# Multiplying the block scales back on VectorE instead of GpSimd in a quantised feed-forward

### Which function is being tuned?

```python
def block_qdq_weight(w, block=BLOCK, bits=WBITS):
    out_f, in_f = w.shape
    wb = w.reshape(out_f, in_f // block, block)
    qmax = 2 ** (bits - 1) - 1
    scale = jnp.maximum(jnp.max(jnp.abs(wb), axis=-1, keepdims=True) / qmax, 1e-12)
    wq = jnp.clip(jnp.round(wb / scale), -qmax - 1, qmax) * scale
    return _ste(w, wq.reshape(out_f, in_f))
...
wg = block_qdq_weight(w_gate)
wu = block_qdq_weight(w_up)
wd = block_qdq_weight(w_down)
xq = act_qdq(x)
up = act_qdq(jnp.einsum('bsh,ih->bsi', xq, wu))
gate = act_qdq(jnp.einsum('bsh,ih->bsi', xq, wg))
sig = fixed_qdq(jax.nn.sigmoid(gate), sigmoid_scale)
gate = act_qdq(gate * sig)
o = act_qdq(gate * up)
return jnp.einsum('bsi,hi->bsh', o, wd)
```

### Which lines change?

The rounding is split: one operation on VectorE adds the constant, and a second one takes it off and multiplies by the broadcast scales. GpSimd's product, and its wait for the rounding, go away; its other work in this layer stays.

```diff
@@ block_scales
     dve.tensor_tensor(blocks, blocks, inv.unsqueeze(2).to_broadcast([P, n, BLOCK]), ALU.mult).then_inc(s.scaled, 1)
     dve.wait_ge(s.scaled, k + 1)
-    dve.tensor_scalar(raw, raw, ROUND, -ROUND, ALU.add, ALU.add).then_inc(s.rounded, 1)
-
-
-def scale_back(pool, s, W, raw, k, slot):
-    blocks = raw.rearrange("p u (b k) -> p (u b) k", k=BLOCK)
-    n = blocks.shape[1]
-    pool.wait_ge(s.rounded, k + 1)
-    pool.tensor_tensor(blocks, blocks, W.scale[:, slot, 0:n].unsqueeze(2).to_broadcast([P, n, BLOCK]),
-                       ALU.mult).then_inc(s.wq_ready, 1)
+    dve.tensor_scalar(raw, raw, ROUND, None, ALU.add).then_inc(s.rounded, 1)
+    dve.wait_ge(s.rounded, k + 1)
+    dve.scalar_tensor_tensor(out=blocks, in0=blocks, scalar=-ROUND, in1=scale.unsqueeze(2).to_broadcast([P, n, BLOCK]),
+                             op0=ALU.add, op1=ALU.mult).then_inc(s.wq_ready, 1)
@@ ffn2_stage, GpSimd
                 factors(0, NB - 1, 1)
-                scale_back(pool, s, W, weights[:, slots_of(0), :], 0, 0)
                 factors(NB - 1, NB, 3)
...
-                for k in range(1, FIRST_DOWN + 2):
-                    scale_back(pool, s, W, weights[:, slots_of(k), :], k, k % 2)
-                    if k == FIRST_DOWN // 2:
-                        pool.wait_ge(L3.bias_loaded, 16)
-                        pool.tensor_tensor(L3.bias_product[:], L3.bias[:, 0, :], L3.bias[:, 1, :],
-                                           ALU.mult).then_inc(L3.product_made, 1)
+                pool.wait_ge(L3.bias_loaded, 16)
+                pool.tensor_tensor(L3.bias_product[:], L3.bias[:, 0, :], L3.bias[:, 1, :],
+                                   ALU.mult).then_inc(L3.product_made, 1)
@@ ffn2_stage, GpSimd, the block of the down product
-            for k in range(FIRST_DOWN + 2, BATCHES):
-                scale_back(pool, s, W, weights[:, slots_of(k), :], k, k % 2)
             seam_factors(pool, M, n6, 0, 4)
```

### What does the profiler show before the change?

How to read it: one execution, slowest core, us unless ns; L and a number is a source line. 1 busy time by engine, 2 the same in 40 slices (tenths; PEclk the granted TensorE clock), 3 DMA queues, 4 the chain that set the end, 5 groups by cost and what they waited for, 6 DMA issues and landing times. The chain is left out here.

```text
span 2343.6 us, 34939 instructions
## 1 busy us (share of the span) xinstructions
PE 2165.3 (92%) x12134; PEld 1809.8 (77%) x12134; DVE 1533.4 (65%) x3119; ACT 1129.1 (48%) x3304; POOL 333.4 (14%) x439
## 2 busy tenths in 40 slices
PE   6999999999999999999899999999999789899933
PEld 5888888888878887888788888888888567647720
DVE  6666666666754346668556456556556788897699
ACT  5665655555532224665245355345354334765443
POOL 1222222222210000000011011011011011001100
PEclk9999999999999999999999999999999899998966
DMA  4100110010031100000001001001021000011000
GB/s 163 46 19 28 46 46 19 28 46 19 1 113 54 36 27 1 1 27 28 36 28 37 19 28 37 19 28 37 19 91 37 10 27 5 36 36 39 1 1 36
DMA packets 26741, 79.33 MB, mean 34 GB/s; under 512 B 3552, under 2 KB 9440, under 8 KB 21216
## 3 DMA queue, kind: packets, MB, share of 16 engines
q1 hardware_dynamic: 26592, 77.31, 9.6%
HBM read 75.20 MB, written 2.10 MB: 33 GB/s over the span
## 5 line engine op out<-in xcount | busy, mean ns | idle before, releaser
L57 PE MATMUL banks<-m_nT_hi,o_wide_hi 128*128 128x256 f32 (+1 forms) x800 | 263.8, 330 | 1.4 <-DVE m_nT_lo L365 1.4
L58 PE MATMUL banks<-m_nT_lo,o_wide_hi 128*128 128x256 f32 (+1 forms) x800 | 256.8, 321 | 0.0
L59 PE MATMUL banks<-m_nT_hi,o_wide_lo 128*128 128x256 f32 (+1 forms) x800 | 256.6, 321 | 0.0
L57 PEld LDWEIGHTS banks<-m_nT_hi,o_wide_hi 128*128 128x128 f32 x800 | 150.4, 188 | 17.2 <-DVE m_nT_lo L365 1.8
L58 PEld LDWEIGHTS banks<-m_nT_lo,o_wide_hi 128*128 128x128 f32 x800 | 150.7, 188 | 15.0
L59 PEld LDWEIGHTS banks<-m_nT_hi,o_wide_lo 128*128 128x128 f32 x800 | 150.4, 188 | 13.2
L2143 ACT ACTIVATE o_wide_hi<-banks 128x1024 fp32r<-128x1024 f32 x64 | 65.8, 1028 | 142.3 <-PE banks L2000 142.3
L670 ACT ACTIVATE a_probs<-a_probs,a_neg_max 128x128 f32<-128x128 f32 x256 | 99.8, 391 | 59.6 <-DVE a_neg_max L819 59.6
L2249 DVE TENSOR_TENSOR o_wide_lo<-banks,o_wide_hi 128x1024 fp32r<-128x1024 f32 x64 | 78.3, 1223 | 69.0 <-ACT o_wide_hi L2143 69.0
L2115 ACT ACTIVATE a_probs<-banks,a_neg_max 128x256 f32<-128x256 f32 x256 | 117.7, 478 | 9.8 <-DVE a_neg_max L2212 9.8
L57 PE MATMUL banks<-a_w_o_hi,a_oT_hi 128*128 128x512 f32 x288 | 114.6, 398 | 4.4 <-DVE a_oT_lo L1575 2.5
(11 more groups left out here) (489 smaller groups left out, 6391.5 us busy)
## 6 DMA issues: line engine op xcount, KB each, us to landing
o_raw<-in_L_xattn_Wq SPq DMA_DIRECT2D x16, 1024.0 KB, 5.0
o_raw_o<-in_L_xattn_Wo SPq DMA_DIRECT2D x16, 1024.0 KB, 4.8
o_raw<-in_L_ffn_Wgu SPq DMA_DIRECT2D x7, 1024.0 KB, 4.9
o_raw_kv<-in_L_xattn_Wkv SPq DMA_DIRECT2D x12, 512.0 KB, 5.7
l_weights<-in_L_ffn_gate_up SPq DMA_DIRECT2D x22, 256.0 KB, 5.7
f_raw_d<-in_L_ffn_Wd SPq DMA_DIRECT2D x7, 512.0 KB, 3.6
l_weights<-in_L_ffn_down SPq DMA_DIRECT2D x11, 256.0 KB, 3.3
m_x<-in_x SPq DMA_DIRECT2D x4, 512.0 KB, 5.5
```

What stands on the lines that cost most here:

```text
L57: pe.matmul(out, sh, mh, start=first, stop=False)
L58: pe.matmul(out, sh, ml, start=False, stop=False)
L59: return pe.matmul(out, sl, mh, start=False, stop=last)
```

### How fast was the old version?

| what | value |
|---|---|
| time, median of three runs | 2343.09 us (2340.45 to 2343.29) |
| the profiled execution's own time | 2345.48 us |
| its span | 2343.6 us |
| TensorE busy | 2165.3 us (92%) |
| VectorE busy | 1533.4 us (65%) |
| ScalarE busy | 1129.1 us (48%) |
| GpSimd busy | 333.4 us (14%) |

### Did it help?

New time over old: 1.0065, so slower.

| what | before | after |
|---|---|---|
| time, median of three runs | 2343.09 us | 2358.53 us (2358.49 to 2358.70) |
| ratio to before | | 1.0065, 95% interval 1.0048 to 1.0082 |
| the profiled execution's own time | 2345.48 us | 2358.53 us |
| its span | 2343.6 us | 2356.6 us |
| VectorE busy | 1533.4 us | 1548.7 us |

What follows compares the result with a forecast made beforehand. VectorE was taken to bound the gate units, with TensorE waiting for its remainder. Of about 20 us added to VectorE, 9.6 + 2.4 + 1.2 + 1.2 + 0.6 + 1 = 16 us reach the end: 2359 us, between 2351 and 2364.

Steps and rivals of the forecast that it cites:

- the new operation stands on the path in the loop over the gate units: Gate units: TensorE waits for VectorE's remainder, so the path runs through VectorE and the new operation counts in full.
- the load of a unit: Gate units: VectorE's round with a batch takes 6.6 us against TensorE's period of 6.0 us, so added work counts.
- The first batch was put at half: Very first batch: costs 0.6 us, because VectorE is idle for 0.6 us just behind it.
- the loop's term: Gate loop: eight gate units cost 9.6 us, the two batches ahead of the second and third unit 2.4 us.
- The forecast's eight gate units: Gate loop: eight units with a batch, where the new operation counts in full, 9.6 us together.
- hardly anything waits: Quantised feed-forward: GpSimd loses 32.1 us of work on which hardly anything waits.
- The batches from 10 to 12: Last of the gate units' batches, one among the up units (1.2 us), one in the output loop (1.2 us): full cost.
- The down product was to lose 1 us: Down product: VectorE's 7.9 us of waits for ScalarE's copies take in most of four batches' 4.3 us; 1 us remains.
- The way to the other side: Front: GpSimd's 1.9 us per batch plus hand-over really ends last, slack takes in the rest; about 2341 us.

### Why was the prediction right in its main step and wrong in two others?

The kernel took 2358.5 us where 2359 us was forecast. That close a hit is partly luck: misses of opposite sign hide in it, and the kernel before gave a median of 2343.1 us in one set of runs and of 2339.4 us in another.

- **Main cause, as forecast: the new operation stands on the path in the loop over the gate units.** VectorE's program order there is batch (two units of weights being quantised), remainder of the next unit, extremes of this one, and TensorE can't start the next product without the remainder, the part of a unit's transpose that ScalarE's copy leaves over. Each batch from 2 to 10 puts one operation of 1.23 us, 1.26 us with its gap, ahead of a remainder. In the two traces VectorE falls behind by 1.26 us at each of nine batches, 2 to 10, and by 1.02 us at batch 1. From the start of batch 1 to the remainder behind batch 9 the kernel takes 83.1 us instead of 70.3 us, and TensorE waits 19.3 us for remainders instead of 9.3 us. With the operation on VectorE in this loop alone the kernel was 15.7 us slower (interval 10 to 21 us) and the stretch 83.2 us; with it everywhere else it was 2.8 us slower (-0.7 to 6.3) and the stretch 70.2 us.
- **The order counts, not the load alone.** The prediction held the load of a unit (6.6 us against TensorE's 6.0 us) to be what passes on the cost. The same instructions with the remainder ahead of the batch ended 4.9 us behind the kernel before (interval 2.1 to 7.7 us) instead of 15.4 us (11 to 19 us). TensorE still waited 9.3 us for remainders, 4.0 us of it in units where VectorE needs 7.8 us. How the loss divides between order and load is not shown, as the kernel before was not run in that order.
- **The first batch was put at half, 0.6 us, for an idle time of 0.6 us behind it:** this held; VectorE's next operation fell behind by 0.55 us.
- **Size of the loop's term: 12.0 us forecast for ten batches, 14.2 us in the traces, from the start of batch 1 to the remainder behind batch 10.** (The forecast's eight gate units are seven and the first up unit.) The ten steps are 12.4 us. Most of the other 1.8 us came with the clock: from the start of batch 1 to the remainder behind batch 9 the granted clock fell from 0.98 to 0.92, and TensorE was busy for 69.3 us with the 284 matmuls that took 64.2 us. In the unit behind batch 2 it waited 2.4 us for the remainder, and right behind that wait, from 1906.9 to 1910.2 us, the granted clock was 0.50, the lower level of 1.2 GHz. From that product's first matmul to the next transposes it was 7.3 us, where the same unit took 5.7 us before, and VectorE's idle time until that product's extremes grew from 3.1 to 5.4 us. With the remainder first the clock of the stretch was 0.98.
- **The step that failed: "hardly anything waits" on GpSimd's product.** No wait shows it, but its hold on VectorE did cost time: five VectorE operations lasted 4.9 us longer beside it than without it. The batches from 10 to 12 were to cost 3.6 us; the stretch that holds them took 145.7 us before and after. Of the 3.6 us, 2.6 us came back by the copy and the output product set free; what took in the last 1.0 us is not shown. With GpSimd's product cut to 32 columns and nothing else changed that stretch took 142.7 us, and the kernel was 3.3 us faster (interval 0.5 to 6.1 us). So the change does give back what the hold cost, in the same places where it adds work.
- **The down product was to lose 1 us, the rest of its added work going into waits for ScalarE; it lost nothing that shows.** The stretch went from 50.4 to 47.3 us; with GpSimd's product left in it, at a like clock (0.93 for 0.96), it took 48.0 us. VectorE's wait for ScalarE's copies fell from 7.9 to 4.4 us, and three subtractions are no longer held.
- **The way to the other side, a slow hand-over by GpSimd at the front, gave nothing back.** The wait was there, but VectorE's product in GpSimd's place made it no shorter: TensorE waited 4.1 us for GpSimd's products before and 5.0 us for VectorE's after. The line of before:

```profile
PE banks L2670 <- POOL l_weights L2475: 4.1, 2, 2.6
```

Open stays how much of the profiled pair's 2.3 us ahead of the layer, where both programs are the same, and of the 2.8 us with the operation outside the loop, is the clock's scatter from run to run, and where the 4.9 us of the remainder-first kernel arise.

### What carries over to other kernels?

Price an operation moved to another engine by what stands behind it in that engine's program order: here 1.2 us in front of the operand that TensorE needs next cost their full length, and the changed kernel with that operand moved ahead of them lay 5 us behind the kernel before instead of 15. Look in the trace also for operations of the other engine that last longer than their kind while the one to be removed runs; here the hold was in no table of waits. And when a forecast hits, add up its terms by stretch all the same, for misses may cancel.

### What did the runs show of the hardware?

VectorE operations held by GpSimd's product ended shortly behind it: a product with both operands in SBUF took 2.82 us instead of 1.23 us and ended 1.1 us behind GpSimd's end, a subtraction in SBUF took 1.75 instead of 0.48 us and ended 0.3 us behind it (2132.3 against 2132.0 us); a reduction out of PSUM beside it kept its 1.21 us. The Trainium skill, page "SBUF — State Buffer", section "Who interferes with whom", describes this as a port pair that VectorE and GpSimd lock for a whole instruction, for VectorE operations with two SBUF inputs (against a GpSimd operation that reads SBUF) or in a mode that uses both ports, and says that the one that comes second fully blocks. The trace agrees: the subtraction that ran when GpSimd's product came up at 2073.20 us was not stretched (0.75 us), and it was GpSimd's product that took 2.35 us there instead of 1.92 us.

The scatter of one kernel's time follows the granted clock: 26 runs of the kernel before lie from 2335.5 us, at a mean clock of 0.967, to 2346.9 us, at 0.960. Differences of 3 us, as with the new operation outside the loop alone or with GpSimd's product cut short, need many runs.
